# Eight chained stages on one core: scaling and first transposes at the end of the stage before, x loaded inside the first attention, small weights loaded a stage early

## What was changed

There is no load stage any more. The first attention loads a quarter of x, then its weights, then the rest of x; it takes the statistics of the first 4 groups before it starts, and of the other 12 in its first four steps, three at a time. TokenScales can work on a range of tiles and gives its steps one by one. Every stage but the last works out the scales of the first two groups for the next stage (`next_scales`, at its group 12 or 13), and scales, transposes and copies them as if they were its groups 16 and 17; the next stage is given them (`first_group_given`) and works out the scales of all tiles in its own first group. The L1 attention's, L1 and L2 feed-forward's and the routers' weights are loaded one or more stages before. L0's feed-forward copies its transposed weights on two engines, from two banks, where it was one engine. In the last stage's loop three things stand elsewhere: the copy of yT, the exponents, the routing steps with the addition of the output.

```diff
-        self.x = sb("x", [P, NT + G, D])
+        self.x = sb("x", [P, NT, D])
...
+def first_group_given(pe, xh_ready, groups, xt_done, xT_ready, xT_split=None):
+    pe.sem_inc(xh_ready, groups)
+    pe.sem_inc(xt_done, 1)
+    pe.sem_inc(xT_ready, 1)
+    if xT_split is not None:
+        pe.sem_inc(xT_split, 2)
...
# wide_attention
+        scales = TokenScales(c, f"A{tag}", sb, sem, (0, NT) if paired else (4 * G, NT))
+        first_scales = None if paired else TokenScales(c, f"AF{tag}", sb, sem, (0, 4 * G))
+        next_scales = TokenScales(c, f"AN{tag}", sb, sem, (0, 2 * G), twice=tag == "L0")
+        next_at = 12 * Q
...
                 if not paired:
+                    load_x(0)
+                    sp.dma_start(c.ident[:, :], dram["ident"]).then_inc(ident_in, 16)
                     for dst, name in ((wv[:, :, :], "wv"), (wo[:, :, :], "wo"), (wq[:, :, :], "wq"), (wk[:, :, :], "wk")):
                         sp.dma_start(dst, dram[tag + name]).then_inc(w_in, 16)
                 sp.dma_start(bo[:, :], dram[f"{tag}bo"]).then_inc(bo_in, 16)
                 first_contexts(sp, c, "ctxP", ct, ct_in)
                 if tag == "L0":
+                    for q in range(1, 4):
+                        load_x(q)
                     c.ahead.load_ternary(sp)
+                    c.ahead.load_small(sp)
+                    c.ahead.load_narrow(sp)
...
# VectorE of wide_attention
-                scales.compute(dve)
-                normalise_group(nc, dve, c, 0, xh_ready, xt_done)
+                if not paired:
+                    stats_of_loaded(0, 4)
+                    for scale_step in first_scales.steps(dve):
+                        scale_step()
+                    normalise_group(nc, dve, c, 0, xh_ready, xt_done)
+                scale_steps = scales.steps(dve)
...
+                        if not paired and m < 4:
+                            stats_of_loaded(4 + 3 * m, 7 + 3 * m)
+                        if not paired and m in (3, 5):
+                            scale_steps.pop(0)()
+                        if m >= next_at and (m - next_at) % 2 == 0 and next_steps:
+                            next_steps.pop(0)()
...
# narrow_attention: the queue's loads
-                for dst, name in loads:
-                    sp.dma_start(dst[:, :], dram[tag + name]).then_inc(w_in, 16)
                 first_contexts(sp, c, "ctxP", ct, ct_in)
+                c.ahead.load_piecewise(sp)
...
# masked_ffn, TensorE, ScalarE and VectorE
-                transpose_group(nc, pe, c, xt_bank, 0, xh_ready, xt_done)
+                first_group_given(pe, xh_ready, 2, xt_done, xT_ready)
...
-                scales.roots(act)
...
+                            if i == 0:
+                                act.wait_ge(scales.ready, 1)
+                            if i == NG - 2:
+                                act.wait_ge(next_scales.ready, 1)
                             scale_group(nc, c, i + 2, xh_ready)
...
# gated_moe, ScalarE
+                        if n == LAG and i > 0:
+                            keep_output(i - 1)
                         if a > 1:
                             silu_of(a)
                         if a > 0:
                             high_part(a - 1)
                         if n == 1 and i + 1 < NG:
                             keep_transposed(nc, act, c, bank, i + 1, (i + 1) % 2, xt_done, xT_ready)
-                        if n == 4 and i > 0:
-                            keep_output(i - 1)
-                        if n == 3 and i + 1 < NG:
+                        if n == 4 and i + 1 < NG:
                             exponents(i + 1)
...
# gated_moe, VectorE
-                        if n == 5 and i + 1 < NG:
+                        if n == 6 and i + 1 < NG:
                             dve.wait_ge(e_ready, i + 2)
-                        if n in (5, 7, 9, 11) and i + 1 < NG:
-                            for _ in range(min(5, len(steps))):
+                        if n in (6, 8, 10) and i + 1 < NG:
+                            for _ in range(min(7, len(steps))):
                                 steps.pop(0)()
-                            if n == 11:
+                            if n == 10:
                                 ch.close()
-                        if n == 6 and i > 0:
+                        if n == 7 and i > 0:
                             add_output(i - 1)
```

More of the change, by code:

```diff
@@ L88, in __init__, with cols @@
         self.natural = [second[:, m * 2304:(m + 1) * 2304].rearrange("p (n f) -> p n f", f=P) for m in range(2)]
+        small = ctx.enter_context(nc.sbuf_tensor("ahead_small", [P, 27], F32))
+        self.order, self.affine, self.router0, self.router3 = small[:, 0:8], small[:, 8:10], small[:, 10:18], small[:, 18:27]
+        taken_cols = [4608]
+        def cols(n, rows=P):
+            taken_cols[0] += n
+            return second[0:rows, taken_cols[0] - n:taken_cols[0]]
+        self.narrow = {n: cols(w, rows) for n, w, rows in (
+            ("wq", P, D), ("wk", P, CTX), ("wv", P, CTX), ("wo", D, P), ("bq", 1, P), ("bk", 1, P), ("bv", P, P),
+            ("bo", D, P), ("mask", 4, P))}
+        taken_cols[0] = 0
+        self.piecewise = {"w1": cols(512), "b1": cols(4), "w2": cols(512).rearrange("p (n d) -> p n d", d=D), "b2": cols(D)}
+        self.masked = {"m1": cols(64), "m2": cols(512, 65), "w1": cols(512),
+                       "w2": cols(512).rearrange("p (n d) -> p n d", d=D), "b2": cols(D)}
+        self.before64 = cols(P)
         self.gate = second[:, 0:1764].rearrange("p (n f) -> p n f", f=126)
@@ L96, in load_attention, with load_small, load_narrow, load_piecewise @@
             sp.dma_start(dst, self.dram[tag + name]).then_inc(loaded, 16)
+    def load_small(self, sp):
+        for dst, name in ((self.order, "first8"), (self.affine, "L0affine"), (self.router0, "L0router"),
+                          (self.router3, "L3router")):
+            sp.dma_start(dst, self.dram[name]).then_inc(self.small_in, 16)
+    def load_narrow(self, sp):
+        for name, dst in self.narrow.items():
+            sp.dma_start(dst, self.dram["L1" + name]).then_inc(self.narrow_in, 16)
+    def load_piecewise(self, sp):
+        for name, dst in self.piecewise.items():
+            sp.dma_start(dst, self.dram["L1" + name]).then_inc(self.piecewise_in, 16)
+    def load_masked(self, sp):
+        for name, dst in self.masked.items():
+            sp.dma_start(dst, self.dram["L2" + name]).then_inc(self.masked_in, 16)
+        sp.dma_start(self.before64, self.dram["before64"]).then_inc(self.masked_in, 16)
     def load_ternary(self, sp):
@@ L251, in take_stats @@
     nc.vector.tensor_copy(c.stats[:, bass.ts(i, G), :], c.group_stats[:, :, :])
[L256 to L286, removed]
@@ L291, with __init__, root, steps @@
-class TokenScales:
[L295 to L308, removed]
+class TokenScales:
+    def __init__(self, c, tag, sb, sem, tiles=(0, NT), twice=False):
+        self.c, self.twice, self.tiles = c, twice, slice(*tiles)
+        self.first = sb(f"first_rstd{tag}", [P, tiles[1] - tiles[0]]) if twice else None
+        self.sums_ready, self.root_ready, self.chain = (sem(f"{n}{tag}") for n in ("var_eps_ready", "root_ready", "scales_chain"))
+        self.ready = sem(f"scales_ready{tag}")
+    def root(self, act, n=0):
+        act.wait_ge(self.sums_ready, n + 1)
+        self.c.nc.scalar.activation(self.c.root[:, self.tiles], self.c.var_eps[:, self.tiles], ACT.Sqrt)\
+            .then_inc(self.root_ready, 1)
+    def steps(self, dve):
@@ L309, in compute @@
         c, vector = self.c, self.c.nc.vector
-        r = c.rstd[:, 0:NT]
+        r, var, root, newton = (a[:, self.tiles] for a in (c.rstd, c.var_eps, c.root, c.newton))
+        variance = c.stats[:, self.tiles, 1]
         count = [0]
@@ L317, in link, with sums @@
             dve.wait_ge(self.chain, count[0])
[L319 to L327, removed]
-            dve.wait_ge(self.root_ready, n + 1)
[L329 to L334, removed]
+        def sums():
+            vector.tensor_scalar(var, variance, EPS, None, ALU.add).then_inc(self.sums_ready, 1)
@@ new lines, in refine, with middle @@
+        def refine(n):
+            dve.wait_ge(self.root_ready, n + 1)
+            link(vector.reciprocal(r, root))
+            link(vector.tensor_tensor(newton, r, r, ALU.mult))
+            link(vector.tensor_tensor(newton, newton, var, ALU.mult))
+            link(vector.tensor_scalar(newton, newton, -0.5, 1.5, ALU.mult, ALU.add))
+            link(vector.tensor_tensor(r, r, newton, ALU.mult))
+        def middle():
+            refine(0)
+            link(vector.tensor_copy(self.first[:, :], r))
+            link(vector.tensor_tensor(newton, r, r, ALU.mult))
+            link(vector.tensor_tensor(newton, newton, variance, ALU.mult))
+            vector.tensor_scalar(var, newton, EPS, None, ALU.add).then_inc(self.sums_ready, 1)
@@ L342, in first_contexts @@
+        return [sums, middle, end] if self.twice else [sums, end]
```

(139 more changed lines are left out.)

184 lines of the change are left out of this document (84 added, 100 removed).

## The computation

```python
x = x + _L0_xattn_ref(_layernorm(x), ctx_768, ...)   # 8 heads of 128
x = x + _L0_ffn_ref(_layernorm(x), ...)              # second norm with gamma, beta; ternary weights; shared expert + top 1 of 8
x = x + _L1_xattn_ref(_layernorm(x), ctx_768, ...)   # 16 heads of 8, with biases
x = x + _L1_ffn_ref(_layernorm(x), ...)              # 512 hidden, piecewise linear GELU on a fixed-point grid
x = x + _L2_xattn_ref(_layernorm(x), ctx_768, ...)   # 16 heads of 64
x = x + _L2_ffn_ref(_layernorm(x), ...)              # argmax of mask logits picks the columns of w1 and w2
x = x + _L3_xattn_ref(_layernorm(x), ctx_768, ...)   # 16 heads of 64
x = x + _L3_ffn_ref(_layernorm(x), ...)              # gated experts, top 2 of 8, and a shared expert with a sigmoid gate
```

## Where the time went without the edit

| | |
|---|---|
| time, median of 3 (range) | 3660.9 us (3655.3 to 3662.48) |
| profiled execution, its time / its span | 3659.06 / 3657.2 us |
| TensorE (PE) busy | 3428.6 us, 94% of the span |
| VectorE (DVE) busy | 2463.9 us, 67% |
| ScalarE (ACT) busy | 2013.7 us, 55% |
| GpSimd (POOL) busy | 1253.6 us, 34% |
| mean granted clock of TensorE | 0.973 of full speed |
| load stage: statistics of 16 groups on VectorE | from 5.5 to 28.9 us |
| first product of the first attention / its first projection | 38.5 / 48.0 us |
| last stage begins (barrier passed) | 2995.6 us |

### One profiled run, no edit

One profiled execution on the slowest core, in us unless ns is written; L12 is line 12 of the kernel. 1 busy time (PEld: TensorE's weight loads), 2 busy tenths in 40 slices (PEclk: granted clock), 3 DMA queues, 4 the chain that ended last, 5 costly groups with the idle time before them and its releaser, 6 DMA issues. The chain is left out here.

```text
span 3657.2 us, 99395 instructions
## 1 busy us (share of the span) xinstructions
PE 3428.6 (94%) x43362; PEld 2802.3 (77%) x43362; DVE 2463.9 (67%) x4857; ACT 2013.7 (55%) x3448; POOL 1253.6 (34%) x932
## 2 busy tenths in 40 slices
PE   5999899998999898999999899999999989999898
PEld 4888788887887455888888777788888867777776
DVE  5987555554666799666666656666666667776676
ACT  2545455554665786555555444455555555555554
POOL 1222233334553333222222223322222225545554
PEclk9999999998999999999999999999999989999999
DMA  2000000001000000000000000100000000000000
GB/s 103 11 11 10 2 1 1 1 1 35 15 15 8 7 1 6 6 7 7 9 7 9 15 17 1 43 7 8 7 7 9 7 2 1 12 6 6 7 6 12
DMA packets 15466, 40.64 MB, mean 11 GB/s; under 512 B 3227, under 2 KB 4827, under 8 KB 14138
## 3 DMA queue, kind: packets, MB, share of 16 engines
q1 hardware_dynamic: 15034, 34.29, 3.1%
HBM read 30.09 MB, written 4.19 MB: 9 GB/s over the span
## 5 line engine op out<-in xcount | busy, mean ns | idle before, releaser
L649 ACT ACTIVATE projL<-bank 128x512 f32<-128x512 f32 (+1 forms) x640 | 371.9, 602 | 650.5 <-PE bank L229 634.7
L456 POOL TENSOR_TENSOR probL<-probL,invL 128x1024 f32<-128x1024 f32 x160 | 304.6, 1904 | 1187.9 <-DVE invL L736 1187.9
L1610 POOL TENSOR_TENSOR h_loM<-hM,h_hiM 126x512 fp32r<-126x512 f32 x224 | 290.0, 1295 | 311.5 <-ACT h_hiM L1739 308.8
L542 PEld LDWEIGHTS bank<-valuesL,probTL 64*64 64x64 f32 x10240 | 280.7, 134 | 69.4 <-issue 54.9
L542 PE MATMUL bank<-valuesL,probTL 64*64 64x128 f32 x10240 | 319.7, 274 | 13.0 <-ACT probTL L659 13.0
L725 DVE TENSOR_REDUCE neg_maxL<-bank 128x16 f32<-128x1024 f32 x160 | 195.9, 1225 | 184.9 <-PE bank L561 152.6
L1306 PEld LDWEIGHTS bank<-w2T,hM 128*128 128x128 f32 x2304 | 277.2, 192 | 36.7 <-ACT hM L1362 21.7
L1306 PE MATMUL bank<-w2T,hM 128*128 128x128 f32 x2304 | 283.3, 276 | 14.7 <-ACT hM L1362 14.7
L740 DVE COPY valuesL<-bank 128x512 f32<-128x512 f32 x320 | 213.6, 679 | 119.5 <-PE bank L229 113.8
L1362 ACT ACTIVATE hM<-bank,ahead_scales 128x512 f32<-128x512 f32 x288 | 184.2, 685 | 195.8 <-PE bank L229 195.6
L733 DVE TENSOR_REDUCE totalL<-probL 128x16 f32<-128x1024 f32 x160 | 194.8, 1217 | 126.8 <-ACT probL L664 126.6
(11 more groups left out here) (297 smaller groups left out, 9003.8 us busy)
## 6 DMA issues: line engine op xcount, KB each, us to landing
ct0L<-in_ctxP SPq DMA_DIRECT2D x24, 192.0 KB, 2.4
ct1L<-in_ctxP SPq DMA_DIRECT2D x24, 192.0 KB, 2.4
x<-in_x SPq DMA_DIRECT2D x4, 1024.0 KB, 8.8
out<-x SPq DMA_DIRECT2D x8, 512.0 KB, 2.6
nct<-in_ctxP SPq DMA_DIRECT2D x16, 192.0 KB, 2.4
ahead_second<-in_L0w SPq DMA_DIRECT2D x2, 1152.0 KB, 11.5
ahead_second<-in_L3gate SPq DMA_DIRECT2D x1, 882.0 KB
ahead_second<-in_L3up SPq DMA_DIRECT2D x1, 882.0 KB
```

The costliest lines, as they stand in the source:

```text
L456: nc.gpsimd.tensor_tensor(segments(prob[:, slot, :]), segments(prob[:, slot, :]), per_segment(inv[:, slot, :]), ALU.mult).then_inc(prob_re ...
L542: last = nc.tensor.matmul(o_bank[b * SEQ:(b + 1) * SEQ, t, u * D:(u + 1) * D], probT[t * SEQ:(t + 1) * SEQ, 2 * s + u, b * SEQ:(b + 1) * SEQ],
L649: nc.scalar.activation(proj[:, u, :], rot.bank(step, f"P{u}")[0:rows, :], ACT.Copy, scale=scale if paired and u % 2 == 0 else 1.0).then_in ...
L1610: nc.gpsimd.tensor_tensor(h_lo[:, a % SLOTS, :], h[:, a % 3, :], h_hi[:, a % SLOTS, :].bitcast(F32), ALU.subtract).then_inc(lo_ready, 1)
```

## Forecast, written ahead of the run

TensorE was taken to bound the kernel, busy for 3428.6 of 3657.2 us. Gains of 14 (start) + 30 (boundaries) + 55 (last stage's loop) = 99 us off 3660.9 gave about 3562 us, range 3525 to 3605.

## On the chip

Change in run time: -2.3%.

The changed kernel takes 3575.3 us (median of 4, 3568.2 to 3580.3) against 3660.9 us before: ratio 0.9767, 95% interval 0.9746 to 0.9789, faster by some 85 us. The profiled execution has a span of 3570.3 us, 86.9 less than the 3657.2 of before. TensorE's busy time fell by only 14.3 us (3414.3 us, 3428.6 before); the rest of the gain is idle time of TensorE that is gone.

What follows compares the result with a forecast made beforehand.

Steps and rivals of the forecast that it cites:

- 14 (start): Start of the kernel: first folding product waits less, less the statistics' cost in the first attention; net 14 us.
- 30 (boundaries between stages): Stage boundaries: first transposes no longer wait for scaling, 37 us, less transposes moved to the previous end; net 30 us.
- 55 (last stage's loop): Last stage's loop: yT copied one slot earlier, routing chain ended one chunk earlier, part of the low clock regained; 55 us.
- 35 (copy of yT): Last stage's loop: copying yT one slot earlier aims at 37.3 us in 15 waits; 35 us expected.
- 12 (gates): Last stage's loop: ending the routing chain one chunk earlier aims at 19.1 us in 16 waits; 12 us expected.
- 8 (clock): Last stage's loop: part of 26 us lost to the low clock (granted 0.96) comes back; 8 us expected.
- a way to the other side: Steady groups: bunched routing steps and statistics make VectorE late, the low clock spreads, about 3685 us; slower given 0.03.
- 20 less 6: Start: first folding product's wait falls from 38.5 to near 18 us; twelve groups' statistics in the first attention give back 6.
- 37 less 7: Boundaries: scaling waits of first transposes save 37 us; moving these transposes to the previous end costs 7 times about 1 us.
- the 3 and 1 left: Boundaries: savings of 3 and 1 us set for two of the other stage starts, within the 37 us.

## Review

### Why the prediction was right, and where its terms were off

The prediction was 3562 us in a range of 3525 to 3605, summed as 14 (start) + 30 (boundaries between stages) + 55 (last stage's loop) = 99 us. The kernel took 3575.3, 85.6 us less than before. In the traces (86.9 us) the three terms are 14.6, 15.3 and 57.0: the direction, the places and two of three sizes were right, the middle term was twice too large. In two of the terms parts that were wrong cancelled.

**The main cause is the loop of the last stage.** There TensorE waited 37.3 us for the copy of yT and 19.1 us for the gates, and part of the loop ran at the lower clock; with three moves in the order of ScalarE's and VectorE's work (the copy of yT earlier, the exponents and the routing steps later) both waits are nearly gone and the clock is 1.00. With these moves alone the kernel before went from 3662.7 to 3604.2 us; with them undone the changed kernel went to 3628.6, 53 us up. The starts and ends of the stages, the larger part of the diff, make up the other 30 us or so.

**Last loop, forecast 55 as 35 (copy of yT) + 12 (gates) + 8 (clock), measured 57 in the traces.** The sum was right, its parts were not all. For each of 15 groups the time ahead of the down product fell by 2.30 us (34 us in all, 35 forecast), that ahead of the gates' transposes by 1.26 (19, 12 forecast), and the clock gave back some 20 (8 forecast), an estimate: 1.3 us a group over all those distances between products in which neither kernel waits, 0.69 of it among the gate and up products. Against this a new wait came that the forecast had only as a way to the other side: the spreading product waits for h, 1.17 us a group, 17.5 in all. The routing steps bunched seven at a time on VectorE hold it up: with steps, exponents and addition where they were and the copy of yT early, this time is back at its 2.32 us a group. Two gains taken too small and one cost left out cancelled, so that the sum came out is luck in part.

The forecast put the gain on an earlier copy of yT. What held that copy for the most part was ScalarE's switch to the table for exp and back, 1.28 us each, ahead of it: with only the exponents moved behind a copy that stays late, the longest wait for it fell from 2.7 to 1.1 us and the clock rose from 0.97 to 1.00. So the moves are not a sum: with the copy put back late and the rest kept, the kernel took 3576.6 us; with the copy early and the rest back, 3579.1. Moving the exponents alone gave little (3612.4 us; by the length of a group 16 of the loop's 54 us): the waits for yT and for the gates both stay, 1.26 and 1.64 us a group above the changed kernel, and h is still late, since silu of the next chunk then waits for the switch and five routing steps stand ahead of its h.

The clock fell to 1.2 GHz behind 12 of the 14 waits of 2.6 us in the loop of the kernel before; in the run with the exponents alone moved, with waits of at most 1.6 us, the granted clock of the loop's middle is 1.00. Every kernel with the long wait had the gates' wait of 1.6 us as well, so what the long wait alone costs in clock was not tested. The Trainium skill, "TensorE: Matmul & The Clock Gate", section "What's actually happening", says that the clock passes all or half of its pulses by how busy the array has been; the trace agrees, with product starts 0.23 or 0.43 us apart and few between.

**Start, forecast 20 less 6, measured 26.0 less 11.4.** The net, 14.6, is what was forecast, from two errors. The prediction put the first product's wait down to weights queued behind the whole x and to a barrier. The barrier alone held them: x had landed within 15 us and the queue stood empty until 28.8, for the barrier behind VectorE's statistics of all 16 groups. The first folding product now starts at 10.6 us, not at 18. On the other side, leaving the twelve groups' statistics out of the attention gave 5.7 us of the 11.4 that its inner part lost, close to the 6 forecast; the other 5.7 were not in the forecast.

**Boundaries, forecast 37 less 7, measured 30.9 less 15.6.** This is the term that makes the miss. The seven starts came out near or below the forecast (8.1 and 6.9 behind the L2 and L1 attentions where 8 and 8 stood, 5.4 for 6 at L1's attention, 4.1 for 4 at L2's, 4.7 for 7 in the last stage, 1.0 and 0.7 for the 3 and 1 left). Between their starts and their ends the six stages from L0's feed-forward to L3's attention lose 15.6 us of their lead, where 7 was set for transposes moved to the end of the stage before. That cost does not exist: in the kernel before each stage but the last transposed a group of zeros at its end, and the inner parts have as many transposes in both traces (64 in most stages). The 7 us were charged for nothing, and 15.6 us of another kind were left out. The traces show what came in: a second set of scales (for the next stage) in every stage but the last, and table switches of ScalarE for its square roots amid other functions: 18 square roots where there were 9, and 97 table loads where there were 77. In L0's feed-forward, which loses 5.7 us, this is seen in the first group, two square roots of 0.26 us with a load on each side, and TensorE waits 1.05 us for h behind either (the second root runs at 417.55):
```profile
412.10 1.28 ACT L324 ACT_TABLE_LOAD   x1
413.40 0.26 ACT L324 ACTIVATE root<-var_eps 128x64 f32<-128x64 f32 x1
413.67 1.28 ACT L1446 ACT_TABLE_LOAD   x1
```
```profile
415.71 0.50 PE L282 MATMUL bank<-xT_hi,w1T 128*128 128x512 f32 x1 [1.05 <-ACT hM L1446]
...
419.85 0.50 PE L282 MATMUL bank<-xT_hi,w1T 128*128 128x512 f32 x1 [1.05 <-ACT hM L1446]
```
In that stage the waits for ScalarE's h grow from 14.7 to 18.2 us. L1's feed-forward loses more, 6.4 us, and its waits are for VectorE, which is busy 93% of it; before and after:
```profile
PE bank L1966 <- DVE ph L2077: 6.0, 18, 0.9
...
PE bank L1957 <- DVE ppart L2072: 1.3, 1, 1.3
```
```profile
PE bank L2041 <- DVE ph L2156: 6.8, 16, 1.6
...
PE bank L2032 <- DVE ppart L2151: 4.6, 4, 1.4
```
So the traces show some 3.5 us of the 15.6 as waits for ScalarE in the one stage and 4.1 us as waits for VectorE in the other. No run took the second set of scales out, so neither what sets off VectorE's waits nor the rest is shown.

### What to carry to other kernels

Before crediting an earlier copy, look at what stands ahead of it in its engine's own order: here two table loads for two tiny exponentials delayed a 0.6 us copy and made 1.6 of the 2.7 us that TensorE waited for it in each group. Two edits that clear the same obstacle don't add up, so price them together, by the obstacle. And work moved out of a stage's start into a loop is paid for where the receiving engine is full (the statistics on VectorE in the first attention, 5.7 us) or must switch tables (the square roots in L0's feed-forward); at a start, ask whether a queue is busy or merely held by a barrier.

### What was not expected of the hardware

- A short wait is dear twice. Clearing waits of 2.6 and 1.6 us a group brought back about 1.3 us more a group through the clock (the distances in which nothing waits), while two waits of 1.6 and 1.1 us in the same group (with the exponents alone moved) left the clock at 1.00.
- Small VectorE operations stretch. The operation on 128x4 elements that feeds the sigmoid gate took 159 ns on average with routing steps and exponents where they were and the copy early, and 1275 ns with the exponents alone moved. In the kernel before it took 772 ns on average (14 of them). In the run with the exponents alone moved it once ran from 3234.53 to 3235.81, and GpSimd's subtraction from 3234.49 to 3235.78. That one holds the other was not tested.
- The DMA engines moved 409 and 369 GB/s in two stretches of 5 us at the start with x, weights and contexts queued together.
